# The down low-rank product of a mixture-of-experts stage: three passes instead of five, and one gate and up tile earlier

### What is the reference?

```python
def _fused_linear(x, W, qa, qb, scale, w):
    out = x @ W.T
    a = jnp.einsum('th,krh->tkr', x, qa)
    b = jnp.einsum('tkr,khr->tkh', a, qb)
    mix = jnp.einsum('tkh,tk->th', b, w)
    return out + scale[None, :] * mix
...
def expert(muW, gW, gqa, gqb, gs, uW, uqa, uqb, us, dW, dqa, dqb, ds, w):
    xe = x + w @ muW.T
    gate = jax.nn.silu(_fused_linear(xe, gW, gqa, gqb, gs, w))
    up = _fused_linear(xe, uW, uqa, uqb, us, w)
    return _fused_linear(gate * up, dW, dqa, dqb, ds, w)
```

### What was edited?

The high and low parts of the down low-rank weights are laid side by side in a buffer of their own (dq0, dq1), so that one pass makes the product with both: the high weights' result lands on partitions 0 to 63, the low weights' on 64 to 127. Two passes do the first 128 features (with high and low activations), one the last 48. VectorE evicts all 128 partitions, and then makes the low part in two operations (subtract, then add the lower half of the bank). Two small operations per expert fill the new buffer. The product moves from behind the third gate and up tile to between the second and the third; on VectorE and ScalarE its evictions move between the two feature products.

```diff
-def split_low(pool, stage, w, low_done, all_done, count):
+def down_qa(w):
+
+    return w[:, DQ_AT:MU_AT].rearrange("p (k r) -> p k r", k=DK)
+
+
+def beside(dq):
+
+    return dq[:, :].rearrange("p (k h r) -> p k h r", k=DK, h=2)
+
+
+def split_low(pool, stage, w, dq, low_done, all_done, count):
 
     pool.tensor_tensor(w.lo[:, :], stage[:, :], w.hi[:, :].bitcast(F32), ALU.subtract).then_inc(low_done, 1)
-    pool.wait_ge(low_done, count)
+    pool.wait_ge(low_done, 2 * count - 1)
+    pool.tensor_tensor(beside(dq)[:, :, 1], down_qa(stage), down_qa(w.hi).bitcast(F32), ALU.subtract).then_inc(low_done, 1)
+    pool.wait_ge(low_done, 2 * count)
...
+                    pool.tensor_copy(beside(dq0)[:, :, 0], down_qa(stage))
                     pool.tensor_copy(W0.hi[:, :], stage[:, :]).then_inc(expert_hi, 1)
...
-            def gate_up(g, u, slot, first):
+            def gate_up(g, u, slot, first, tiles):
                 w, x = W[slot], xe[u % 2]
-                for n in range(3):
+                for n in tiles:
...
-                w, x = W[slot], innerT[u % 2]
-                product(pe, dlow_bank[0:KR, :], w[:, DQ_AT:DQ_AT + KR], x[:, 0:CT], last=False)
-                qa = slice(DQ_AT + KR, DQ_AT + 2 * KR)
-                pe.matmul(dlow_bank[0:KR, :], w.hi[:, qa], x.hi[:, CT:2 * CT], start=False, stop=False)
-                pe.matmul(dlow_bank[0:KR, :], w.lo[:, qa], x.hi[:, CT:2 * CT], start=False, stop=True
+                w, x = dq[slot], innerT[u % 2]
+                both = lambda k: w[:, k * 2 * KR:(k + 1) * 2 * KR]
+                pe.matmul(dlow_bank[:, :], both(0), x.hi[:, 0:CT], start=True, stop=False)
+                pe.matmul(dlow_bank[:, :], both(0), x.lo[:, 0:CT], start=False, stop=False)
+                pe.matmul(dlow_bank[:, :], both(1), x.hi[:, CT:2 * CT], start=False, stop=True
                           ).then_inc(dlow_ready, 1)
...
-                    gate_up(g, u, u // CHUNKS, not before)
                     slot, ahead = (u - 1) // CHUNKS % 2, not (last and u >= UNITS - 2)
+                    gate_up(g, u, u // CHUNKS, not before, (0, 1))
                     if before:
                         down_low(g, u - 1, slot)
+                    gate_up(g, u, u // CHUNKS, not before, (2,))
...
+                act.activation(beside(dq[n])[:, :, 0], down_qa(stage), ACT.Copy)
                 act.activation(W[n].hi[:, :], stage[:, :], ACT.Copy).then_inc(w_hi, 1)
...
-                    if not (first and u == 0):
-                        dlow_high(g, u - 1)
+                        if k == 0 and not (first and u == 0):
+                            dlow_high(g, u - 1)
...
-                dve.tensor_tensor(dlow_bank[0:KR, :], dlow_bank[0:KR, :], spread[c][0:KR, :], ALU.mult).then_inc(dlow32_ready, 1)
+                dve.tensor_tensor(dlow_bank[:, :], dlow_bank[:, :], spread[c][:, :], ALU.mult).then_inc(dlow32_ready, 1)
...
-                dve.tensor_tensor(innerT[u % 2].lo[at], dlow_bank[0:KR, :], innerT[u % 2].hi[at].bitcast(F32), ALU.subtract
-                                  ).then_inc(dlow_lo, 1)
+                dve.tensor_tensor(dlow_rest[:, :], dlow_bank[0:KR, :], innerT[u % 2].hi[at].bitcast(F32), ALU.subtract
+                                  ).then_inc(dlow_rest_ready, 1)
+                dve.wait_ge(dlow_rest_ready, count(g, u + 1))
+                dve.tensor_tensor(innerT[u % 2].lo[at], dlow_bank[KR:P, :], dlow_rest[:, :], ALU.add).then_inc(dlow_lo, 1)
...
                     inner_product(g, u, 0, first and u == 0)
-                    inner_product(g, u, 1, first and u == 0)
                     ahead = not (last and u >= UNITS - 2)
                     if not (first and u == 0):
                         dlow_product(g, u - 1)
+                        dlow_low(g, u - 1)
+                    inner_product(g, u, 1, first and u == 0)
                     if ahead:
                         dve.wait_ge(xe_lo, count(g, u + 2))
                         xe_sum(g, u + 2, 0)
-                    if not (first and u == 0):
-                        dlow_low(g, u - 1)
```

More of the change, by code:

```diff
@@ L1041, in split_low, with route_and_share @@
     pool.wait_ge(all_done, count)
-def route_and_share(nc, a, r, ident, xT, xT32, w32, W, softT, share_of, soft_dram, stage, scale, W0):
+def route_and_share(nc, a, r, ident, xT, xT32, w32, W, softT, share_of, soft_dram, stage, scale, W0, dq0):
     m = Memory(nc, "route")
@@ L1131, in _ @@
                     pool.wait_ge(expert_scaled, 2)
+                    pool.tensor_copy(beside(dq0)[:, :, 0], down_qa(stage))
                     pool.tensor_copy(W0.hi[:, :], stage[:, :]).then_inc(expert_hi, 1)
                     pool.wait_ge(expert_hi, 1)
-                    split_low(pool, stage, W0, expert_lo, expert_ready, 1)
+                    split_low(pool, stage, W0, dq0, expert_lo, expert_ready, 1)
                 for k in range(SI):
@@ L1348, in _, with experts @@
             shared_out(CHUNKS - 1)
-def experts(nc, a, r, stats, xT, xT32, softT, share_of, soft_dram, stage, scale, W0):
+def experts(nc, a, r, stats, xT, xT32, softT, share_of, soft_dram, stage, scale, W0, dq0):
     m = Memory(nc, "moe")
@@ L1356, in experts @@
     with m.ctx:
-        W = [W0, m.split("W1", WCOLS)]
+        W, dq = [W0, m.split("W1", WCOLS)], [dq0, m.sb("dq1", DK * 2 * KR, F32R)]
         xe32 = m.sb("xe32", DK * CT)
@@ L1368, in experts @@
         innerT = [Split(place(xT.lo, 2 * n), place(xT.lo, 2 * n + 1)) for n in range(2)]
+        dlow_rest = m.sb("dlow_rest", CT, parts=KR)
         shares = m.sb("shares", 2 * B)
@@ L1384, in experts @@
         inner_hi, inner_lo, low_moved = m.sem("inner_hi"), m.sem("inner_lo"), m.sem("low_moved")
-        dlow_ready, dlow32_ready, dlow_hi, dlow_lo = (
-            m.sem("dlow_ready"), m.sem("dlow32_ready"), m.sem("dlow_hi"), m.sem("dlow_lo"))
+        dlow_ready, dlow32_ready, dlow_hi, dlow_rest_ready, dlow_lo = (
+            m.sem("dlow_ready"), m.sem("dlow32_ready"), m.sem("dlow_hi"), m.sem("dlow_rest_ready"), m.sem("dlow_lo"))
         y_ready, r_ready, shares_ready = m.sem("y_ready"), m.sem("r_ready"), m.sem("shares_ready")
@@ L1450, in split_weights @@
                 pool.wait_ge(w_hi, e)
-                split_low(pool, stage, W[n], w_lo, w_ready, e)
+                split_low(pool, stage, W[n], dq[n], w_lo, w_ready, e)
             def xe_low(g, u):
@@ L1820, in program @@
         stage, scale = m.sb("stage", WCOLS), m.sb("scale", SCOLS)
-        W0 = m.split("W0", WCOLS)
-        route_and_share(nc, a, r, ident, xT, xT32, w32, Wroute, softT, share_of, soft_dram, stage, scale, W0)
-        experts(nc, a, r, stats, xT, xT32, softT, share_of, soft_dram, stage, scale, W0)
+        W0, dq0 = m.split("W0", WCOLS), m.sb("dq0", DK * 2 * KR, F32R)
+        route_and_share(nc, a, r, ident, xT, xT32, w32, Wroute, softT, share_of, soft_dram, stage, scale, W0, dq0)
+        experts(nc, a, r, stats, xT, xT32, softT, share_of, soft_dram, stage, scale, W0, dq0)
 def decay_mask(np):
```

### Where does the old version spend its time?

One profiled execution on the slowest core, in us unless ns is written; L12 is line 12 of the kernel. 1 busy time (PEld: TensorE's weight loads), 2 busy tenths in 40 slices (PEclk: granted clock), 3 DMA queues, 4 the chain that ended last, 5 costly groups with the idle time before them and its releaser, 6 DMA issues. The chain is left out here.

```text
span 978.8 us, 15744 instructions
## 1 busy us (share of the span) xinstructions
PE 898.8 (92%) x5588; PEld 790.3 (81%) x5588; DVE 635.4 (65%) x1315; ACT 517.9 (53%) x1218; POOL 366.4 (37%) x252
## 2 busy tenths in 40 slices
PE   5899999999999997788778979999999999999993
PEld 5799999999999996567567757888888888888882
DVE  4656465655656564736748865777767777777775
ACT  4555564746555653315243426665656565656543
POOL 0721222313121221314425125474746564657431
PEclk9999999999999999888879989999999999999997
DMA  6300000000000000300010030211202020200002
GB/s 220 101 7 23 1 21 0 21 11 11 11 11 11 0 12 1 132 1 1 0 63 6 6 103 19 89 61 45 84 22 84 22 86 28 84 21 22 22 2 86
DMA packets 16428, 37.97 MB, mean 39 GB/s; under 512 B 2048, under 2 KB 6912, under 8 KB 15232
## 3 DMA queue, kind: packets, MB, share of 16 engines
q1 hardware_dynamic: 15744, 35.29, 10.7%
q0 software_dynamic: 640, 2.10, 0.7%
HBM read 34.76 MB, written 2.62 MB: 38 GB/s over the span
## 5 line engine op out<-in xcount | busy, mean ns | idle before, releaser
L234 POOL TENSOR_TENSOR att_probs<-att_probs,att_share 128x512 f32<-128x512 f32 x64 | 66.3, 1039 | 190.8 <-DVE att_share L517 190.8
L421 ACT ACTIVATE att_probs<-att_score,att_bias 128x128 f32<-128x128 f32 x256 | 90.5, 380 | 41.4 <-DVE att_bias L508 41.2
L1456 POOL TENSOR_TENSOR all_xT_hi<-moe_xe,all_xT_hi 128x1024 fp32r<-128x1024 f32 x31 | 74.5, 2405 | 96.0 <-ACT all_xT_hi L1598 96.0
L1464 POOL TENSOR_TENSOR all_xT_lo<-moe_inner,all_xT_lo 128x512 fp32r<-128x512 f32 x64 | 82.8, 1294 | 70.1 <-ACT all_xT_lo L1638 66.8
L1706 DVE TENSOR_TENSOR moe_inner<-moe_gu,moe_silu 128x512 f32<-128x512 f32 x64 | 44.0, 688 | 83.2 <-ACT moe_silu L1634 65.6
L1638 ACT ACTIVATE all_xT_lo<-moe_inner 128x512 fp32r<-128x512 f32 x64 | 40.4, 631 | 81.8 <-DVE moe_inner L1706 81.8
L554 DVE SCALAR_TENSOR_TENSOR att_OT_lo<-att_mix,att_bv,att_OT_hi 128x512 fp32r<-128x512 f32 x64 | 45.8, 750 | 58.2 <-ACT att_OT_hi L459 58.2
L459 ACT ACTIVATE att_OT_hi<-att_mix,att_bv 128x512 fp32r<-128x512 f32 x64 | 43.5, 703 | 66.3 <-PE att_mix L50 66.3
L48 PE MATMUL att_proj<-att_xT_hi,att_Wq_hi 128*128 128x256 f32 x256 | 75.0, 293 | 2.3 <-DVE att_Wq_lo L482 1.6
L48 PE MATMUL att_acc<-att_Wo_hi,att_OT_hi 128*128 128x256 f32 x256 | 73.1, 285 | 1.6 <-DVE att_OT_lo L554 1.6
L50 PE MATMUL att_proj<-att_xT_hi,att_Wq_lo 128*128 128x256 f32 x256 | 72.2, 282 | 0.0
(11 more groups left out here) (293 smaller groups left out, 2875.0 us busy)
## 6 DMA issues: line engine op xcount, KB each, us to landing
all_stage<-in_expert_w SPq DMA_DIRECT2D x8, 1152.0 KB, 5.8
moe_spread<-soft_dram SPq DMA_DIRECT2D x64, 128.0 KB
all_scale<-in_expert_scale SPq DMA_DIRECT2D x8, 320.0 KB, 6.2
att_xT<-in_xT SPq DMA_DIRECT2D x8, 256.0 KB, 3.1
att_stage<-in_Wq SPq DMA_DIRECT2D x4, 512.0 KB, 7.5
att_stage<-in_Wo SPq DMA_DIRECT2D x4, 512.0 KB, 6.0
att_x_tok<-in_x_tok POOLq DMA_DIRECT2D x8, 256.0 KB, 3.1
out<-all_r SPq DMA_DIRECT2D x4, 512.0 KB, 4.4
```

Of the source, the lines that this page charges most:

```text
L234: pool.tensor_tensor(p3, p3, each, ALU.mult).then_inc(prob_ready, 1)
L421: ins = act.activation(p_[:, c], score[b][:, c], ACT.Exp, bias=bias[b][:, h:h + 1], scale=SCALE, accum_out=m_[:, h:h + 1])
L1456: pool.tensor_tensor(xe[u % 2].lo[:, :], xe32[:, :], xe[u % 2].hi[:, :].bitcast(F32), ALU.subtract).then_inc(xe_lo, 1)
L1464: pool.tensor_tensor(innerT[u % 2].lo[at], inner[at], innerT[u % 2].hi[at].bitcast(F32), ALU.subtract).then_inc(inner_lo, 1)
```

### What were the times without the change?

| | |
|---|---|
| time, median of 3 | 981.67 us (981.2 to 981.7) |
| profiled execution | 980.49 us, its span 978.8 us |
| TensorE matmul busy | 898.8 us, 92% |
| TensorE weight load busy | 790.3 us, 81% |
| VectorE busy | 635.4 us, 65% |
| ScalarE busy | 517.9 us, 53% |
| GpSimd busy | 366.4 us, 37% |
| mean granted TensorE clock | 0.966 |

### What did the forecast say?

TensorE was taken to set the pace in the expert stage, busy for all of two 50 us windows. 981.7 - 14.7 for the passes + 1.0 for other costs = 968.0 us, range 966.0 to 973.0.

### Faster or slower?

Run time went down by 0.78%.

The changed kernel takes 974.44 us (median of 5, 969.88 to 975.08) against 981.67 us (median of 5, 978.43 to 981.70): ratio 0.9922, 95% interval 0.9906 to 0.9937. That is 7.2 us faster, about half of the 13.7 us that were forecast, and 1.4 us above the stated range. Measured once more beside other kernels on another occasion it took 972.60 us (median of 6), ratio 0.9915 (0.9892 to 0.9937) to the 980.87 us of the kernel before beside it.

A forecast was written before the change was run, and what follows sets the result against it.

The forecast's parts named there:

- the gain of the passes: Expert stage, down low-rank product: three passes instead of five, 32 units x 2 x 0.23 us, 14.7 us less, nearly all on the path.
- the allowance of 1 us: Expert stage: 1.0 us added back for late units with weight splits and the longer serial end of the kernel.
- units with a weight split: Expert-stage units with the weight splits, where GpSimd runs late: may lose some tenths of a us each.
- the serial end: End of the kernel, one serial chain: the extra operation costs 0.7 us and the passes give back 0.46.
- the deadline on VectorE's side: Following input's first half: ready some 5.3 us after the second gate and up tile; TensorE arrives at about 5.8.
- the added VectorE operation: One VectorE operation of 0.68 us per unit, 22 us in all, on an engine with a quarter of its time idle.
- VectorE's idle quarter: Expert stage: VectorE busy 36.5 and 37.3 us of two 50 us windows, room for the added 22 us.
- The rival side: Round trip stalls VectorE behind ScalarE; TensorE waits over 0.5 us in each of 32 units, about 984 us; chance of slower 0.03.

### Why was the prediction wrong in size?

The direction and the gain of the passes were right; the allowance of 1 us for what the new order costs was too small.

**Right: two passes in each of 32 units, 14.7 us.** A pass with 128 weight columns starts 0.23 to 0.24 us before the next, as one with 64 did. Two units of the changed kernel without a weight copy take 22.18 us (the product's eviction starts at 652.30 and, two units later, at 674.48), 11.09 each, against 11.59 us before: 0.5 us less per unit. The Trainium skill, in "TensorE: Matmul & The Clock Gate", section "Wait — 56ns, not 53.3ns?", gives the distance of matmuls at 2.4 GHz as the columns of the moving operand over the clock plus about 2.5 ns, so 215.7 ns for 512 columns. The number of weight columns doesn't stand in it, and the trace agrees with that: 0.23 us with 64 and with 128. The 0.23 us themselves are a little more than the page has, and the measurement decides.

**Wrong: 1 us for everything else, the step that failed.** The prediction said that units with a weight split, where GpSimd runs late, may lose some tenths each, and that the serial end costs 0.7 us for the added operation and gives 0.46 back. The main cause of the missing 7 us is TensorE's waits in seven units for ScalarE's copy of the low part of the last 48 features: the profile lists them with 4.3 us, and they cost 6.1 us. The first and its surroundings:

```profile
603.89 0.40 PE L1539 MATMUL moe_gu<-moe_low_pair,all_W_lo 128*128 128x512 f32 x1
606.15 0.50 PE L1551 MATMUL moe_dlow<-all_xT_lo,all_dq 128*128 128x512 f32 x1 [1.86 <-ACT all_xT_lo L1629]
606.49 0.40 PE L1552 MATMUL moe_dlow<-all_xT_lo,all_dq 128*128 128x512 f32 x1
```

Two starts that would lie 0.46 us apart over two passes lie 2.60 apart, so 2.1 us are lost; in each of the six later units it is 0.66 us (the same three starts are 785.78, 786.57 and 786.90 in one of them), 4.0 in all. The product now comes a whole tile, nine passes or about 2 us, earlier, so it needs that copy 2 us earlier; but in a unit with a weight copy, ScalarE does a new fill of 0.29 us and a copy of 2.12 us first. With only the fill taken out of the queue the six short waits fell from 0.4 to 0.2 us each and the kernel took 969.99 us. With ScalarE's copy of the 48 features ahead of the weight copy, the first weight copy done before the first unit, and the fill later, all three, these seven waits were gone and the kernel took 966.23 us, against 972.60 us for the changed kernel on the same occasion. The prediction looked for the deadline on VectorE's side alone and named GpSimd as the late engine in those units; GpSimd was done over 4 us before (781.31 against 785.89).

**The balance in one pair of traces.** From the first input sum of the stage to the end of the program the kernel before took 397.7 us, the changed one 390.1 us: 7.6 less, where the passes give 14.6. Of the 7.0 us that are missing, 6.1 are the seven waits. The rest is in the serial end. From the last gate and up pass to the end of the program it is 25.2 us before (from 953.59) and 26.6 us in the changed kernel (from 945.54), 1.4 us longer, where the prediction had 0.2; some 0.6 of it is a fall of the granted clock (last section). In a second profile of the changed kernel it is 25.9 us, 0.7 longer. These two terms add up to a few tenths more than is missing; the kernel before has some short waits of its own. The stage began 0.9 us later in the changed kernel, which varies from run to run (2.0 us earlier in the second profile of the same kernel).

The eighth wait at the product, 1.7 us before the very last one, is none of the loss. There is no weight copy in the queue there; ScalarE itself stood idle for GpSimd:

```profile
951.25 0.63 ACT L1629 ACTIVATE all_xT_lo<-all_xT_lo 48x512 fp32r<-48x512 f32 x1 [1.37 <-POOL all_xT_lo L1478]
```

The kernel before stood still as long just ahead, at the second half of the down projection:

```profile
958.31 0.39 PE L48 MATMUL moe_y<-moe_W_hi,all_xT_lo 112*128 112x256 f32 x1 [1.74 <-DVE all_xT_lo L1694]
959.84 0.39 PE L48 MATMUL moe_dlow<-all_xT_lo,moe_W_hi 128*64 128x512 f32 x1
```

From the last gate and up pass to the last product it is 6.25 us before (953.59 to 959.84) and 6.39 us after (945.54 to 951.93), and with the seven waits gone and this one left, the kernel took 966.23 us.

**In part luck: 14.6 us with the seven waits gone.** The 966.23 us are 14.6 us under the kernel before beside it, nearly the sum for the passes. But in the profiles the stage is 13.3 us shorter (384.4 against 397.7), and 2.0 us come from a stage that began earlier, before the changed code.

**Half right: the added VectorE operation.** It was priced by VectorE's idle quarter and one deadline, and by 0.7 us at the end. With the operation left out (the low weights' product isn't added then) the changed kernel took 969.56 us in place of 972.60, so in the early place it costs about 3 us, most of it in the last two units and behind them. What was not seen is how much hung on the place: with three passes and two operations in the old place the kernel took 990.25 us, 9.6 slower than the kernel before, and with one operation there 970.96 us, 9.9 faster. In the old place the operation lies on a chain from the third tile's silu to the second half of the down projection, and TensorE waited at its end in each of the 32 units; in the units with a weight copy the chain ran through that copy too. The early place starts this chain a tile sooner. By itself, with five passes and one operation, it costs 1.6 us (982.31 us, against 980.69), so passes and place don't add up as separate gains: the place is worth 17 to 18 us, but only to a kernel with the added operation.

**The rival side** (a stall of VectorE behind ScalarE in every unit, about 984 us) had an engine that matters but not the units and not the reader: it was TensorE that waited for ScalarE, in seven units, since only there a long copy is in the queue. A wait in every unit did come when the product was left in the old place, at VectorE's low part, and there it cost more than the rival had.

### What carries over to other kernels?

When a consumer moves earlier, write down every producer it waits for, and look at each one's in-order queue in the worst unit of the period, not the typical one: here a 2.1 us copy that comes once in four units stood before 0.6 us of work that TensorE needed. In a stage where TensorE never idles, a saved pass is worth its full distance only if no chain through the other engines is as long as the new period; one VectorE operation of 0.7 us on such a chain turned a gain of 9.9 us into a loss of 9.6. Price a wait by the distance of the starts around it and not by the idle time that a profile lists: 0.66 us, not 0.4, here. Small new fills belong behind the urgent work of a queue, and first copies into the idle time before the loop.

### What did the runs show of the hardware?

After the same wait the granted clock of TensorE fell to a half in some executions and not in others. In the changed kernel's first profile it did in the last unit, around the 1.7 us of idle:

```profile
951.93 0.80 PE L1551 MATMUL moe_dlow<-all_xT_lo,moe_dq 128*128 128x512 f32 x1 [1.68 <-ACT all_xT_lo L1629]
952.52 0.63 PE L1552 MATMUL moe_dlow<-all_xT_lo,moe_dq 128*128 128x512 f32 x1
952.95 0.63 PE L1553 MATMUL moe_dlow<-all_xT_lo,moe_dq 128*128 128x512 f32 x1
953.61 0.70 DVE L1705 TENSOR_TENSOR moe_dlow<-moe_dlow,moe_spread 128x512 f32<-128x512 f32 x1 [2.38 <-PE moe_dlow L1553]
```

The granted clock was 0.50 from 952 to 956 us, the 1.2 GHz level, and the passes there start 0.43 us apart (952.52 to 952.95), against 0.23. In the second profile of the same kernel, with the same idle of 1.7 us, the clock stayed full until after the last matmul, and the span was 969.5 in place of 972.1 us, of which 2.0 came from the start of the stage. That the idle causes the fall wasn't tested by itself, and by these two profiles it is worth 0.6 us up to the last eviction.

It happened behind the first wait of the stage as well. Both profiles of the changed kernel have the clock at 1.00 after the 1.9 us in the second unit. The one with the old order in the last unit only, the same work up to there, fell to a half behind that wait, and so did the one without the added VectorE operation:

```profile
606.34 0.44 PE L50 MATMUL moe_gu<-all_xT_hi,all_W_lo 128*128 128x512 f32 x1
606.58 0.63 PE L48 MATMUL moe_gu<-all_xT_hi,all_W_hi 128*128 128x512 f32 x1
607.01 0.63 PE L49 MATMUL moe_gu<-all_xT_hi,all_W_hi 128*128 128x512 f32 x1
```

Eight passes lie 0.41 to 0.43 us apart there, 1.6 us lost. So one wait of 1.9 us cost about 2 us in some executions and nearly 4 in others. A repair that takes such a wait away can gain more than the wait, and part of the spread of the changed kernel's times may be this; how often it happens wasn't counted.

The 2.0 us from the start of the stage come from stages that the change leaves nearly untouched, where TensorE isn't always busy and the granted clock goes up and down: between 500 and 550 us its mean was 0.86 in the first profile of the changed kernel and 0.88 in the second, and 0.90 in that of the kernel before. That the clock makes the 2.0 us isn't shown. The changed kernel's times spread from 968.0 to 975.1 us over both occasions, those of the kernel before from 978.3 to 983.7, so that experiments of 2 us and less had to be read from waits in the trace.
